# An encoder of four layers: the work behind the attention in a list-scheduled order for each engine, and layer 3 in two banks

## What was changed

The table of positions is replaced by one list of steps for each engine, in the order in which the engine runs them. In the lists `up.n` and `dn.n` are the two halves of block n, `gu.n` the load of its matrices, `rw` the turning of sorted rows, `res` the store of results, `fr.b` the gathers of batch b, `ta` and `tb` the tables of the convolution, now in parts. `x5`, `lg`, `rs`, `rt`, `sh`, `ct`, `sl` and `of` are the steps of the last batch's routing; `shares` and `owners` are functions of their own, cut from `route` and `slots`. Layer 3 uses bank 4 for its weights and batches 1 and 3, and bank 7 for batches 0 and 2; the experts' output uses bank 6 alone. ScalarE's and VectorE's loops are rewritten as TensorE's is.

```diff
-L3_AT = {("um", -1): 9, ("ft", -1): 14, ("uv", -1): 16, ("pj", -1): 17}
-for _b in range(B):
-    _at = (33, 37, 53, 57)[_b]
-    for _i, _s in enumerate(("comb", "st6", "n6", "c_im", "c_re", "c_sum", "var7", "mul7")
-                            + (("h0", "h1", "h2", "h3") if _b < 2 else ("h",)) + ("proj", "var8", "mul8")):
-        L3_AT[_s, _b] = _at + _i
-N_POS = max(L3_AT.values()) + 1
-L3 = sorted(L3_AT, key=lambda sb: (L3_AT[sb], sb[1]))
-
...
+BACK_SP = steps(
+    "gu.3 gu.4 gu.5 gu.6 gu.7 gu.8 gu.9 res.0 gu.10 gu.11 gu.12 res.1 gu.13 gu.14 gu.15 gu.16 gu.17 res.2 "
+    "gu.18 gu.19 rl.1 gu.20 res.3 gu.21 gu.22 gu.23 res.4 gu.24 gu.25 gu.26 res.5 gu.27 gu.28 gu.29 res.6 "
+    "gu.30 gu.31 gu.32 gu.33 gu.34 gu.35 res.7 gu.36 gu.37 gu.38 res.8 gu.39 gu.40 gu.41 gu.42 res.9 gu.43 "
+    "gu.44 gu.45 res.10 res.11 out.0 out.1 out.2 out.3 "
+)
+BACK_PE = steps(
+    "up.0 up.1 rw.1 um.0 rw.2 dn.0 up.2 x5.3 up.3 lg.3 up.4 dn.1 rw.3 dn.2 up.5 ct.1 dn.3 up.6 rw.4 dn.4 up.7 "
+    "dn.5 up.8 up.9 dn.6 rw.5 dn.7 up.10 dn.8 up.11 dn.9 up.12 dn.10 up.13 dn.11 up.14 dn.12 up.15 dn.13 "
+    "up.16 dn.14 up.17 dn.15 up.18 dn.16 up.19 dn.17 rw.6 dn.18 up.20 dn.19 rw.7 dn.20 up.21 up.22 dn.21 "
+    "up.23 dn.22 rw.8 dn.23 up.24 up.25 dn.24 up.26 dn.25 rw.9 dn.26 up.27 up.28 up.29 dn.27 rw.10 dn.28 "
+    "up.30 dn.29 up.31 up.32 dn.30 rw.11 dn.31 up.33 dn.32 up.34 dn.33 up.35 dn.34 up.36 dn.35 up.37 dn.36 "
+    "n6.0 up.38 dn.37 up.39 dn.38 up.40 dn.39 up.41 dn.40 up.42 ft.0 up.43 dn.41 up.44 dn.42 uv.0 c_sum.0 "
+    "dn.43 up.45 dn.44 var7.0 pj.0 dn.45 n6.1 mul7.0 h0.0 h1.0 c_sum.1 h2.0 var7.1 h3.0 mul7.1 proj.0 h0.1 "
+    "var8.0 h1.1 mul8.0 h2.1 h3.1 n6.2 proj.1 var8.1 mul8.1 c_sum.2 var7.2 n6.3 mul7.2 h.2 c_sum.3 var7.3 "
+    "proj.2 mul7.3 h.3 var8.2 mul8.2 proj.3 var8.3 mul8.3 "
+)
+BACK_ACT = steps(
+    "up.0 up.1 um.0 up.2 x5.3 up.3 up.4 re.3 ta.0 up.5 up.6 up.7 up.8 up.9 up.10 up.11 up.12 up.13 up.14 "
+    "up.15 up.16 up.17 up.18 up.19 up.20 up.21 up.22 up.23 up.24 up.25 up.26 up.27 up.28 up.29 up.30 up.31 "
+    "up.32 up.33 up.34 up.35 up.36 up.37 n6.0 up.38 up.39 up.40 up.41 up.42 up.43 up.44 c_sum.0 up.45 pj.0 "
+    "n6.1 h0.0 h1.0 c_sum.1 h2.0 h3.0 proj.0 h0.1 h1.1 h2.1 h3.1 n6.2 proj.1 c_sum.2 n6.3 h.2 c_sum.3 proj.2 "
+    "h.3 proj.3 "
+)
+BACK_POOL = steps(
+    "sf.2 ta.0 pw5.3 ta.1 ta.2 sf.3 sc.2 sc.3 tb.0 tb.1 fr.0 fr.1 st6.0 st6.1 var7.0 fr.2 var7.1 fr.3 st6.2 "
+    "var8.0 var8.1 st6.3 var7.2 var7.3 var8.2 var8.3 "
+)
+BACK_DVE = steps(
+    "lsc.0 rsd.3 rw.1 up.0 ln5.3 dn.0 up.1 up.2 rw.2 lw.0 rs.3 rt.3 dn.1 up.3 up.4 dn.2 rw.3 sl.1 dn.3 up.5 "
+    "up.6 dn.4 rw.4 dn.5 up.7 sh.3 dn.6 up.8 dn.7 rw.5 up.9 up.10 dn.8 of.1 dn.9 up.11 lw.1 dn.10 up.12 lw.2 "
+    "dn.11 up.13 up.14 dn.12 lw.3 dn.13 up.15 lw.4 dn.14 up.16 up.17 dn.15 dn.16 up.18 dn.17 rw.6 up.19 dn.18 "
+    "up.20 dn.19 rw.7 dn.20 up.21 up.22 dn.21 up.23 dn.22 rw.8 dn.23 up.24 up.25 dn.24 up.26 dn.25 rw.9 dn.26 "
+    "up.27 up.28 dn.27 up.29 dn.28 rw.10 up.30 dn.29 comb.0 up.31 dn.30 up.32 dn.31 rw.11 up.33 dn.32 st6.0 "
+    "up.34 dn.33 up.35 dn.34 n6.0 up.36 dn.35 comb.1 up.37 dn.36 st6.1 dn.37 up.38 up.39 dn.38 n6.1 up.40 "
+    "dn.39 c_im.0 up.41 up.42 ft.0 dn.40 c_re.0 dn.41 c_sum.0 dn.42 up.43 up.44 uv.0 dn.43 up.45 var7.0 dn.44 "
+    "dn.45 c_im.1 mul7.0 c_re.1 c_sum.1 h0.0 h1.0 var7.1 h2.0 h3.0 mul7.1 comb.2 st6.2 h0.1 var8.0 h1.1 h2.1 "
+    "n6.2 mul8.0 h3.1 comb.3 c_im.2 c_re.2 c_sum.2 var8.1 st6.3 mul8.1 n6.3 var7.2 c_im.3 mul7.2 c_re.3 "
+    "c_sum.3 h.2 var7.3 mul7.3 h.3 var8.2 mul8.2 var8.3 mul8.3 "
+)
+
+
+
+L3_STEPS = [("n6", "c_sum", "var7", "mul7") + h + ("proj", "var8", "mul8")
+            for h in (("h0", "h1", "h2", "h3"),) * 2 + ((),) * 2]
 TURN_IN = {}
...
-for _s, _b in L3:
-    if _s in USES_BANK:
-        _bank = 6 if _b == 3 else 7
-        TURN_IN[_s, _b] = (_bank, 1 + sum(v[0] == _bank for v in TURN_IN.values()))
-LN3_ORDER = [(s, b) for s, b in L3 if s in ("c_sum", "proj")]
+for _bk, _of in ((4, (-1, 1, 3)), (7, (0, 2))):
+    _s = [(s, b) for b in _of for s in (("um", "ft", "uv", "pj") if b < 0 else L3_STEPS[b])]
+    TURN_IN.update({sb: (_bk, i + 1) for i, sb in enumerate(_s)})
+L3_SQ = {sb: i + 1 for i, sb in enumerate(sb for sb in BACK_ACT if sb[0] in ("c_sum", "proj"))}
+L3_G = {sb: i + 1 for i, sb in enumerate(sb for sb in BACK_DVE if sb[0] in ("c_im", "c_re"))}
+L3_RS = {({"var7": "c_sum", "var8": "proj"}[sb[0]], sb[1]): i + 1
+         for i, sb in enumerate(sb for sb in BACK_POOL if sb[0] in ("var7", "var8"))}
...
-            sorted_rows(0)
             for n in range(N_GU):
                 matrices(n)
-            sp.wait_ge(S["at_pv"], 2 * NT * NU)
+            sorted_rows(0)
+
+            sp.wait_ge(S["at_pv"], 2 * NT * NG * 3)
             sp.dma_start(iota, iota_d).then_inc(S["ld_i"], 16)
-            for n in range(N_BLK + 1):
-                if n + N_GU < N_BLK:
-                    matrices(n + N_GU)
-                if n == ROWS_AT:
-                    sorted_rows(1)
-                g, j = (n - 1) // BLK, (n - 1) % BLK
-                if n and (j % 4 == 3 or j == BLK - 1):
-                    results(g, j // 4)
-            for b in range(B):
-                bk, n = TURN_IN["mul8", b]
-                sp.wait_ge(l3_free[bk], n)
-                sp.dma_start(out_d[:, b, :], Y[b]).then_inc(out_dma, 16)
+            for step, n in BACK_SP:
+                if step == "gu":
+                    matrices(n)
+                elif step == "rl":
+                    sorted_rows(n)
+                elif step == "res":
+                    results(n // NCH, n % NCH)
+                elif step == "out":
+                    bk, turn_ = TURN_IN["mul8", n]
+                    sp.wait_ge(l3_free[bk], turn_)
+                    sp.dma_start(out_d[:, n, :], Y[n]).then_inc(out_dma, 16)
...
-                if n >= 2:
-                    pe.wait_ge(S["mo_ys"], n - 1)
+                if n:
+                    pe.wait_ge(S["mo_ys"], n)
                 for m, (c0, cn) in enumerate(MT):
                     w = dn[0:cn, bass.ds(e * 3 + m, 1), :].rearrange("p o i -> p (o i)")
-                    mm = pe.matmul(bank[4 + 2 * (n % 2)][:, 0:128], hT[0:cn, n % 2, m * 128:(m + 1) * 128], w, start=(m == 0),
+                    mm = pe.matmul(bank[6][:, 0:128], hT[0:cn, n % 2, m * 128:(m + 1) * 128], w, start=(m == 0),
                                    stop=(m == 2))
...
-                if n == 1:
-
-                    if bk == 7:
-                        pe.wait_ge(S["dp_got"], NGR)
-                    else:
-                        pe.wait_ge(S["mo_ys"], N_BLK)
-                else:
+                if bk == 7 and n == 1:
+
+                    pe.wait_ge(S["dp_got"], NGR)
+                elif n > 1:
                     pe.wait_ge(l3_free[bk], n - 1)
...
-            for i in range(N_POS):
-                if i < N_BLK:
-                    up(i)
-                if 1 <= i < N_BLK + 1:
-                    down(i - 1)
-                if i in TURN_AT:
-                    turn_rows(TURN_AT[i])
-                if i == 2:
-                    turn_x5(B - 1)
-                if i == 3:
-                    logits(B - 1)
-                if i == 7:
-                    count(1)
-                for step, b in L3:
-                    if L3_AT[step, b] == i:
-                        layer3(step, b)
+            for step, n in BACK_PE:
+                if step == "up":
+                    up(n)
+                elif step == "dn":
+                    down(n)
+                elif step == "rw":
+                    turn_rows(n)
+                elif step == "x5":
+                    turn_x5(n)
+                elif step == "lg":
+                    logits(n)
+                elif step == "ct":
+                    count(n)
+                else:
+                    layer3(*of_weights(step, n))
...
-            def tables_arg():
-
+            def tables_arg(part):
+                if part == 1:
+                    ts(tab[:, 0, :], tt[0], MAGIC, ADD)
+                    link(ts(tab[:, 1, :], tt[0], 0.25, ADD, MAGIC, ADD))
+                    return
+                if part == 2:
+                    link(ts(tab[:, 0:2, :], tab[:, 0:2, :], MAGIC, SUB))
+                    tten(tab[:, 0, :], tab[:, 0, :], tt[0], SUB)
+                    link(tten(tab[:, 1, :], tab[:, 1, :], tt[0], SUB))
+                    ts(C("ir"), vc("ph_im"), -1.0, MUL).then_inc(S["ph_arg"], 1)
+                    return
                 pool.wait_ge(S["ld_i"], 16)
...
+            def tables(part):
+                sn, cs = tt[0], tt[1]
+                if part == 1:
+                    tten(tab[:, 0, :], tab[:, 0, :], tab[:, 2, :], ADD)
+                    link(tten(tab[:, 1, :], tab[:, 1, :], tab[:, 3, :], SUB))
+                    ts(tab[:, 2, :], cs, C("gateC"), MUL)
+                    ts(tab[:, 3, :], sn, C("gateC"), MUL).then_inc(S["tab_set"], 1)
+                    return
...
```

(134 more changed lines are left out.)

## The computation

```python
def _L2_ffn_ref(x, router_w, w_gate, w_up, w_down):      # 8 experts, 344 hidden
    probs = jax.nn.softmax(xf @ router_w, axis=-1)
    w, idx = jax.lax.top_k(probs, K)                     # K = 2
    w = w / (jnp.sum(w, axis=-1, keepdims=True) + 1e-06)
    combine = jnp.zeros((T, n_experts), xf.dtype).at[jnp.arange(T)[:, None], idx].add(w)
    for e in range(n_experts):
        h = jax.nn.silu(xf @ w_gate[e]) * (xf @ w_up[e])
        out = out + combine[:, e:e + 1] * (h @ w_down[e])
...
def _L3_attn_ref(x, ...):
    phazor = jnp.exp((phazor_angle * 1j - decay) * ln_phazor_scale)
    filt = phazor ** t * phazor_init                     # t = 0 .. 511
    y = (causal convolution of x and filt + last_conv * phazor ** (t + 1)) * gate   # by FFT in the reference
    return y.real
...
def _L3_ffn_ref(x, fast_b, w_fc, w_proj, u, v, gate):    # ternary weights, 512 hidden
    h = _bitlinear(x, w_fc) + gate * (x @ v.T @ fast_b.T @ u.T)
    r = jnp.maximum(h, 0.0)
    return _bitlinear(r * r, w_proj)
...
x = _layernorm(x + _L2_ffn_ref(x, ...)); x = _layernorm(x + _L3_attn_ref(x, ...)); x = _layernorm(x + _L3_ffn_ref(x, ...))
```

## The kernel as it stood

| | |
|---|---|
| median of 3 runs | 647.19 us (644.71 to 651.93) |
| time of the profiled execution | 651.82 us |
| its span | 650.0 us |
| TensorE busy over the span | 515.6 us (79%) |
| VectorE busy | 422.5 us (65%) |
| ScalarE busy | 313.7 us (48%) |
| GpSimd busy | 162.0 us (25%) |
| TensorE busy from 568 to 584 us, granted clock | 2.35 of 16 us, 0.68 |
| TensorE busy from 584 to 600 us, granted clock | 4.44 of 16 us, 0.50 |

### Its profile

One profiled execution on the slowest core, in us unless ns is written; L12 is line 12 of the kernel. 1 busy time (PEld: TensorE's weight loads), 2 busy tenths in 40 slices (PEclk: granted clock), 3 DMA queues, 4 the chain that ended last, 5 costly groups with the idle time before them and its releaser, 6 DMA issues. The chain is left out here.

```text
span 650.0 us, 9119 instructions
## 1 busy us (share of the span) xinstructions
PE 515.6 (79%) x3106; PEld 261.6 (40%) x3106; DVE 422.5 (65%) x792; ACT 313.7 (48%) x542; POOL 162.0 (25%) x313
## 2 busy tenths in 40 slices
PE   6998967777799999798978879787997578712783
PEld 2543422332222232222312329776997456301441
DVE  3459897987978988889889224693346662226620
ACT  3689867744568877667757753211121122100220
POOL 5430000170000110011011635479172100551010
PEclk9999979899779999989979978799898789965777
DMA  8600000085143300000000145467585230110000
GB/s 304 190 8 1 0 0 1 18 110 67 24 77 56 51 2 4 2 2 2 3 3 2 38 140 155 120 188 233 164 229 149 65 83 17 57 52 0 0 17 16
DMA packets 42740, 43.04 MB, mean 66 GB/s; under 512 B 5240, under 2 KB 39608, under 8 KB 42440
## 3 DMA queue, kind: packets, MB, share of 16 engines
q1 hardware_dynamic: 39496, 36.68, 21.6%
q0 software_dynamic: 3200, 5.78, 3.8%
HBM read 26.58 MB, written 9.18 MB: 55 GB/s over the span
## 5 line engine op out<-in xcount | busy, mean ns | idle before, releaser
L1492 DVE TENSOR_REDUCE mx<-two 128x2 f32<-128x1024 f32 x128 | 152.5, 1218 | 29.8 <-PE two L592 29.6
L975 ACT ACTIVATE tiles<-bank 128x512 f32<-128x512 f32 x256 | 141.3, 596 | 56.9 <-PE bank L621 56.0
L633 PE MATMUL bank<-tiles,VA 128*32 128x256 f32 x1024 | 87.5, 416 | 0.1
L738 PE MATMUL two<-KS,gu 128*128 128x128 f32 x552 | 76.6, 294 | 8.9 <-issue 5.9
L738 PEld LDWEIGHTS two<-KS,gu 128*128 128x128 f32 x552 | 70.9, 197 | 13.0 <-issue 13.0
L1321 DVE TENSOR_TENSOR tiles<-tiles 128x512 f32<-128x512 f32 (+2 forms) x88 | 57.6, 686 | 22.1 <-ACT tiles L1017 14.1
L990 ACT ACTIVATE sgs<-two 128x384 f32<-128x384 f32 x46 | 22.5, 491 | 84.6 <-PE two L738 84.3
L1321 DVE TENSOR_TENSOR hT<-sgs,two 128x384 f32<-128x384 f32 x46 | 25.3, 551 | 58.0 <-PE two L738 50.3
L621 PE MATMUL bank<-QS,KS 51*128 51x512 bf16 x128 | 46.9, 411 | 4.6 <-ACT tiles L975 4.6
L621 PE MATMUL bank<-tiles 51*128 51x512 bf16 x128 | 45.4, 416 | 6.3 <-ACT tiles L975 5.3
L1061 POOL TENSOR_SCALAR mp<-mx 128x16 bf16<-128x16 f32 x16 | 4.1, 257 | 179.5 <-DVE mx L1492 155.3
(11 more groups left out here) (365 smaller groups left out, 837.0 us busy)
## 6 DMA issues: line engine op xcount, KB each, us to landing
gu<-in_gu SPq DMA_DIRECT2D x46, 344.0 KB, 3.6
tiles<-tiles SPq DMA_DIRECT2D x48, 64.0 KB
xs<-fcT SPq DMA_DIRECT2D x10, 256.0 KB, 4.2
QS<-xs SPq DMA_DIRECT2D x7, 256.0 KB, 4.0
dn<-in_dn SPq DMA_DIRECT2D x1, 1536.0 KB, 10.2
QS<-tiles SPq DMA_DIRECT2D x24, 64.0 KB
KS<-tiles POOLq DMA_DIRECT2D x24, 64.0 KB, 7.8
ys<-tiles SPq DMA_DIRECT2D x6, 256.0 KB, 2.5
```

Source lines behind the costliest of these rows:

```text
L633: mm = pe.matmul(bank[6][32 * j:32 * j + 32, q0:q0 + L // 2], VA[b][:, c:c + 32], PT[kt % 2][j][:, q0:q0 + L // 2], start=(kt == 0 and hal ...
L738: mm = pe.matmul(bank[2 * (n % 2) + s][0:cn, m * 128:(m + 1) * 128], gu[:, n % N_GU, s, c0:c0 + cn], x, start=True, stop=True)
L975: act.activation(PT[(i // 4) % 2][i % 4], bank[4 + i % 2][:, :], ACT.Exp, scale=float(HD) ** -0.5).then_inc(S["at_p"], 1)
L1492: dve.reduce_max(dst, two[i % 2][:, :, :], AX.X).then_inc(S["at_max"], 1)
```

## Forecast, written ahead of the run

TensorE's fixed order of expert blocks and layer 3, then its wait behind GpSimd's gathers, was taken to bound the kernel. Terms -17 -7 -3 -4, about -31 us from 647.2, gave 616 us, between 603 and 632.

## Timing with the edit

Faster: a run takes 7.4% less time than it did.

The kernel after takes 600.57 us (median of 4 runs, 596.23 to 606.84) beside 646.66 us for the kernel before on the same chip (with one run more than in the table before): a ratio of 0.926, with a 95% interval of 0.918 to 0.934. The profiled execution took 599.40 us, with a span of 597.5 us. The two profiled spans differ by 52.5 us, 6 more than the medians do. Some executions of every kernel are disturbed, a few per cent longer at a lower granted clock; medians and ranges here are over all executions, ratios over the undisturbed ones alone, and one kernel of the last table, marked there, was profiled in a disturbed one.

What follows compares the result with a forecast made beforehand.

Steps and rivals of the forecast that it cites:

- Work moved from ahead of the last block: TensorE ahead of the last expert block: relu products 5, projection 4.6, centring, variance and turning about seven; 17 us moved behind it.
- Waits in the blocks: TensorE between the expert blocks: 11 us of waits go, some 4 come back in another form, so about 7 us gained.
- Earlier tables and slots: Ahead of the end of the last expert block: earlier tables and slots give perhaps 3 us.
- The end of the last block: TensorE's last expert block was to end near 528 us after the moved work, fewer waits and earlier tables.
- 20 us for the gathers remain: GpSimd behind the last block: the gathers still cost 20 us, as the second batch's statistics stand behind them.
- A shorter tail: From the transpose of batch 2: 5 us shorter as batches 2 and 3 overlap, 1 to 2 us longer by spilled work.
- The way to a slower kernel: One expert-output bank and crowded VectorE cost over 1 us per block, moved work overflows gathers by 10; about 670 us, slower 0.04.

## Looking back

### Why the prediction was right in kind and too small

The main cause of the measured 46 us is that most of layer 3 of the first two batches left the stretch of expert blocks for the time of the last 16 gathers, and with it nearly all waits of TensorE in that stretch. With only those steps put back between the blocks the kernel took 629.15 us against 600.57, so they carry 28.6 us (27 by the ratios, as the chips differ). They cost almost nothing under the gathers (29.5 us from the last block to the transpose of batch 2, against 27.8 with them put back) because two banks and separate orders for GpSimd and VectorE let them fit: with the move but one bank the kernel took 625.08 us, and with the move but the old order of GpSimd's normalizations and VectorE's sums under the gathers 613.92. In the old kernel the later place gave nothing alone (ratio 1.002), the banks nothing (0.998), and both together nothing (1.001).

Two things stay open. The move, the banks and the two orders, put into the old kernel, gave only 1.5% (637.44 us): its blocks took 142.3 us against 123.0. So the later place alone does not shorten the blocks to what they are now; where the lists put the single steps among the blocks counts too, and no run separates the two. And with the steps put back the kernel was still 3.2% faster than before, by parts of the lists and loads that were not taken apart.

The prediction was 616 us with a range of 603 to 632, and the kernel took 600.57, below the range. The direction was right, and so was moving work under the gathers; the waits in the blocks were mis-sized.

- **Work moved from ahead of the last block, 17 us.** From block 20 on, the products that are not expert blocks took 16.2 us less. Right.
- **Waits in the blocks: 11 us, of which 4 come back, so a gain of 7.** This is the step that failed. From block 20 on TensorE's idle time fell from 17.6 to 1.0 us, a gain of 16.6, and none came back there. I had counted only some of the waits (the two long ones at convolution products are 9.0 us of the 17.6) and then taken off a price for VectorE's crowded order that did not come. A likely reason, not tested: in the lists TensorE reaches a step only when VectorE is done with its part. VectorE had batch 0's rows normalized at 485.29 us and TensorE turned them at 487.77; in the kernel before TensorE waited 3.08 us for them. VectorE was busy for 79.8 of the 123.0 us of the blocks, which left room for the steps between its gated products. The positions and banks changed in the old table shortened the blocks to 140.5 us only, with 22.0 us idle; the lists brought them to 123.0 with 10.8. Which part of the lists gives those last 17 us was not separated.
- **The clock.** The sum had no term for it. The stretch from block 20 on, now almost without waits, ran at a granted clock of 1.00 and not 0.90, and the unchanged gate and up products of 26 blocks took 4.4 us less. In the kernel before, the pairs of convolution products behind the stops of 5.50 and 3.50 us took 2.04 and 2.05 us; the first of them, with no stop ahead of it, now takes 1.12.
- **Earlier tables and slots, 3 us.** The part up to block 20 took 59.6 us against 63.9, 4.3 less. About right, though not tested by itself; 2.5 us of it is a shorter stop of TensorE just ahead of block 20 (2.08 us in place of 4.63). Block 0 also began 3.8 us earlier in the profiled run, but its start moved by up to 3 us between kernels with the same load order.
- **The end of the last block, near 528 us.** It came at 510.5. The two steps above and the early part account for that.
- **20 us for the gathers remain.** Right: 23 us with one normalization among them. But that the moved work fits under them was only assumed. It is the condition on which everything rests, and both the orders and the banks decide it: 29.5 us from last block to transpose, against 45.4 with the orders undone, where GpSimd waited 14.78 us for batch 1's normalization before it began to gather, and 45.9 with one bank.
- **A shorter tail, net 3 to 4 us.** It was 5.7 us shorter from the transpose on and 2.2 ahead of it. In the one-bank kernel the part from the transpose on is 65.3 us against 57.6, so the two banks pay there as well, in the new order; in the old one they left it at 63.3.
- **The way to a slower kernel** was one output bank and an overcrowded VectorE at over 1 us a block, and 10 us spilling behind the gathers. The kernel after shows neither price: one output bank, with two banks for layer 3, changed nothing in the old order (0.998), and the blocks got shorter. The spill is real where a condition is missing, 15.9 us with the orders undone and 16.4 with one bank.

The Trainium skill says under "Engine vs sequencer instructions" of "PSUM — Partial Sum Buffer" that the queues of ScalarE, VectorE and GpSimd are strict FIFO (first in, first out). The traces agree: in the old kernel with the later positions and the new banks VectorE waited 9.41 us for a normalization on GpSimd while the sum for batch 2, which did not need it, stood behind.

### What to carry to other kernels

Before work is moved into a gap, list for each engine what will then stand ahead of the step that ends the gap; a move can win 20 us ahead of the gap and lose them in it, as in the old kernel here, until each engine has an order of its own. Parts that measure nothing alone (the banks 0.998, the later place 1.002) can be worth some 22 to 25 and 27 to 29 us in the presence of the others, so undo them in the new kernel before calling them idle. When waits are removed from a stretch of products, count all of the stretch's idle time from its windows, and look at the granted clock beside it.

### What the runs showed of the hardware

A stretch with many short stops can run at the lower clock level for long, and the slower products can cost more than the stops. With one bank for layer 3, TensorE stopped for 2.07 us and then for 0.25 to 1.17 us between most products behind the last block, and the granted clock of that stretch was 0.63 against 0.88: the same 71 instructions took 33.1 us against 22.1, while the idle time differed by 5.4 us. So two thirds of the 16.4 us by which that stretch grew came as slower products.

Short stops alone do not always do this. In the kernel before, TensorE stopped six times for 0.25 to 1.50 us from 552 to 568 us, and the granted clock (1.00, behind the busy times of TensorE, its weight loads, VectorE, ScalarE and GpSimd) stayed at the full level:

```profile
552.00:568.00 16.00, 10.84 (x36) 5.14 (x36) 3.82 (x7) 3.47 (x6) 8.13 (x9) 1.00 0.18 54
```

With one bank the clock was at 0.50 from 521 to 542 us, at 1.00 again from 545 to 548, behind a projection of 5.57 us without a stop, and at 0.50 from 551 to 561. What brought it down was not tested by itself.
